# Low-rank attention: queries of two heads in one product, spread over the partition halves by DMAs

### Which function is being tuned?

```python
latent = jnp.einsum('bnh,rh->bnr', hidden_states, basis_w)            # rank 64
centered = head_residual - jnp.mean(head_residual, axis=0, keepdims=True)
head_mats = core[None] / float(nh) + centered                          # 12 heads, 64 x 64
scores = jnp.einsum('bnr,hrs,bms->bhnm', latent, head_mats, latent) / math.sqrt(float(r))
probs = jax.nn.softmax(scores, axis=-1)
ctx = jnp.einsum('bhnm,bhmd->bhnd', probs, v)                          # v = hidden @ value_w.T + value_b
h = h + ctx                                                            # then layernorm, router, experts
```

### What was edited?

A query product now holds the matrices of two heads side by side, so the lower half of the result is head 2k and the upper half is head 2k + 1. ScalarE copies it to a staging tile `q_couple` (two buffers), VectorE writes the remainders of both heads into the columns of head 2k of `q_lo`. SyncE then issues five SBUF-to-SBUF DMAs per couple: four spread the staged halves to both halves of `q_hi`, one brings the remainder of head 2k + 1 to the lower half. The maxima of a head are sent only after that remainder has landed, as they go into a row that the remainder overwrites. On VectorE the steps within a head are reordered (value bias first in slot 7, statistics and norms spread over slots, the second norm moved from the next image but one into slots 10 and 11), and the reciprocals, products and additions that were made in two row tiles (98 and 128 rows) are made in one of 128. The load of the raw expert weights moves from ahead of the loop to behind image 0's body on SyncE's queue. A few semaphores are merged.

```diff
-PAIRS_BEFORE = {1: 0, 4: 4, 8: 9}
-PAIRS_AFTER = {1: 1, 2: 2, 3: 3, 4: 5, 5: 6, 6: 7, 7: 8, 8: 10, 9: 11, 10: 12, 11: 13}
+PAIRS_BEFORE = {4: 3, 8: 8, 10: 11}
+PAIRS_AFTER = {1: 0, 2: 1, 3: 2, 4: 4, 5: 5, 6: 6, 7: 7, 8: 9, 9: 10, 10: 12, 11: 13}
+COUPLES = HEADS // 2
+COUPLE_SLOT = {0: 0, 1: 1, 3: 2, 5: 3, 7: 4, 9: 5}
+PAIR_COUPLE = [(h - 1) // 2 for h in PAIR_HEAD]
+        def spread(i, k, each):
+            return each * (COUPLES // 2 * i + k // 2 + 1)
...
+            def spread_couple(i, p, k):
+                a, b = 2 * k, 2 * k + 1
+                sp.wait_ge(q_hi_ready, COUPLES * i + k + 1)
+                for h, rows in ((a, slice(0, RANK)), (b, slice(RANK, 128))):
+                    for to in (slice(0, RANK), slice(RANK, 128)):
+                        sp.dma_start(q_hi[to, p, head(h)].bitcast(F32), q_couple[rows, k % 2, :].bitcast(F32)).then_inc(q_hi_in[k % 2], 16)
+                sp.wait_ge(q_lo_ready, COUPLES * i + k + 1)
+                sp.nop(nofuse=True)
+                if not isinstance(i, int) or i > 0 or k > 0:
+                    sp.wait_ge(q_lo_in, 16 * (COUPLES * i + k))
+                sp.dma_start(q_lo[0:RANK, p, head(b)].bitcast(F32), q_lo[RANK:128, p, head(a)].bitcast(F32)).then_inc(q_lo_in, 16)
             def send_maxima(i, p, part):
                 a, b = MAX_PARTS[part]
+                last = min(COUPLES - 1, (b * 128 - 1) // (2 * N))
+                sp.wait_ge(q_lo_in, 16 * (COUPLES * i + last + 1))
...
             def body(i, p, front, prep, post, place, send):   # SyncE
+                if front:
+                    spread_couple(i + 1, 1 - p, 0)
                 if post:
                     send_maxima(i, p, 1)
...
+                if front:
+                    spread_couple(i + 1, 1 - p, 1)
                 if post:
                     send_maxima(i, p, 2)
+                if front:
+                    spread_couple(i + 1, 1 - p, 2)
+                    spread_couple(i + 1, 1 - p, 3)
+                if post:
                     store(i - 1, 1 - p)
                 if front:
                     send_maxima(i + 1, 1 - p, 0)
+                    spread_couple(i + 1, 1 - p, 4)
+                    spread_couple(i + 1, 1 - p, 5)
+                if isinstance(i, int) and i == 0:
+                    sp.dma_start(w1_raw[:, :, :], w1.rearrange("e (c p) h -> p (e c) h", p=128)).then_inc(w1_in, 16)
...
-            def query(i, p, h):                                # ScalarE
-                act.wait_ge(q_mm, HEADS * i + h + 1)
-                act.activation(q_hi[:, p, head(h)], ps_q[:, 0:N], ACT.Copy).then_inc(q_hi_ready, 1)
+            def query(i, k):
+                act.wait_ge(q_mm, COUPLES * i + k + 1)
+                if not isinstance(i, int) or i > 0 or k >= 2:
+                    act.wait_ge(q_hi_in[k % 2], spread(i, k - 2, 64))
+                act.activation(q_couple[:, k % 2, :], ps_q[:, 0:N], ACT.Copy).then_inc(q_hi_ready, 1)
...
-            def query(i, p, h):                                # VectorE
-                dve.wait_ge(q_hi_ready, HEADS * i + h + 1)
-                dve.tensor_tensor(q_lo[0:RANK, p, head(h)], ps_q[0:RANK, 0:N], q_hi[0:RANK, p, head(h)].bitcast(F32),
+            def query(i, p, k):
+                dve.wait_ge(q_hi_ready, COUPLES * i + k + 1)
+                dve.tensor_tensor(q_lo[:, p, head(2 * k)], ps_q[:, 0:N], q_couple[:, k % 2, :].bitcast(F32),
                                   ALU.subtract).then_inc(q_lo_ready, 1)
...
             def body(i, p, front, prep, post, place, send):   # VectorE
+                    if front and h == 7:
+                        value(i + 1, 1 - p, 1)
                     if post and h == 0:
                         maximum(i, p, LAST_PAIRS[0])
-                        if place:
-                            post_norm(i - 2, p)
                         maximum(i, p, LAST_PAIRS[1])
...
-                    if front and h == 7:
-                        value(i + 1, 1 - p, 1)
...
-            def query(i, p, h):                                # TensorE
+            def query(i, p, k):
...
-                pe.matmul(ps_q[:, 0:N], mats_lo[:, h, :, :].rearrange("p a s -> p (a s)"), lat_q[:, p, :], start=True, stop=False)
-                pe.matmul(ps_q[:, 0:N], mats_hi[:, h, :, :].rearrange("p a s -> p (a s)"), lat_q[:, p, :], start=False,
+                both = slice(2 * k, 2 * k + 2)
+                pe.matmul(ps_q[:, 0:N], mats_lo[:, both, :].rearrange("p a s -> p (a s)"), lat_q[:, p, :], start=True, stop=False)
+                pe.matmul(ps_q[:, 0:N], mats_hi[:, both, :].rearrange("p a s -> p (a s)"), lat_q[:, p, :], start=False,
                           stop=True).then_inc(q_mm, 1)
             def scores_by_query(i, p, j, first=False):
-                pe.wait_ge(q_hi_ready, HEADS * i + PAIR_HEAD[j])
+                k = PAIR_COUPLE[j]
+                pe.wait_ge(q_hi_in[k % 2], spread(i, k, 64))
...
                 if h == 0:                                     # scores_by_key
-                    pe.wait_ge(q_lo_ready, HEADS * (i + 1))
+                    pe.wait_ge(q_lo_ready, COUPLES * (i + 1))
+                    pe.wait_ge(q_lo_in, 16 * COUPLES * (i + 1))
```

More of the change, by code:

```diff
@@ L525 @@
 PICK_STEPS = {3: range(0, 2), 4: range(2, 7), 5: range(7, 11), 6: range(11, 15)}
+STATS_SLOT = {1: (0, 1), 2: (2,)}
+NORM_SLOT = {6: 0, 7: 1, 8: 2}
+POST_STATS_SLOT = {5: (0,), 6: (1, 2)}
+POST_NORM_SLOT = {10: (0,), 11: (1, 2)}
 RANK_COL, LOGIT_COL = 400, 448
@@ L585, in attention @@
         mean_mat = sb("mean_mat", [128, RANK])
-        mats_hi = sb("mats_hi", [128, HEADS, 2, RANK], F32R)
-        mats_lo = sb("mats_lo", [128, HEADS, 2, RANK], F32R)
+        mats_hi = sb("mats_hi", [128, HEADS, RANK], F32R)
+        mats_lo = sb("mats_lo", [128, HEADS, RANK], F32R)
         h_front = sb("h_front", [128, 2, NTILES, DIM])
@@ L601, in attention @@
         values = sb("values", [KEYS, 2, 3, HEADS, 32])
+        q_couple = sb("q_couple", [128, 2, N], F32R)
         q_hi = sb("q_hi", [128, 2, CHUNKS_S * 128], F32R)
@@ L671, in attention @@
         q_lo_ready = sem("q_lo_ready")
+        q_hi_in = [sem(f"q_hi_in{i}") for i in range(2)]
+        q_lo_in = sem("q_lo_in")
         s_mm = sem("s_mm")
@@ L762, in prologue @@
                     load(h_back, i, i, back_in)
+                for k in range(COUPLES):
+                    spread_couple(0, 0, k)
+                for part in range(3):
+                    send_maxima(0, 0, part)
+            def spread_couple(i, p, k):
[9 more added lines that the diff above has]
+                sp.dma_start(q_lo[0:RANK, p, head(b)].bitcast(F32), q_lo[RANK:128, p, head(a)].bitcast(F32)).then_inc(q_lo_in, 16)
             def send_maxima(i, p, part):
                 a, b = MAX_PARTS[part]
+                last = min(COUPLES - 1, (b * 128 - 1) // (2 * N))
+                sp.wait_ge(q_lo_in, 16 * (COUPLES * i + last + 1))
+                sp.nop(nofuse=True)
                 sp.wait_ge(max_rows_ready, 3 * i + part + 1)
@@ L787, in body @@
                     send_maxima(i + 1, 1 - p, 0)
+                    spread_couple(i + 1, 1 - p, 4)
+                    spread_couple(i + 1, 1 - p, 5)
+                if isinstance(i, int) and i == 0:
+                    sp.dma_start(w1_raw[:, :, :], w1.rearrange("e (c p) h -> p (e c) h", p=128)).then_inc(w1_in, 16)
             def store(i, p):
[L791 removed]
+                sp.wait_ge(h2_ready, GROUPS * (i + 1))
                 sp.dma_start(h2_dram[bass.ds(i, 1), 0:2 * PTILE, :].rearrange("a (t p) d -> p (a t) d", t=2),
@@ L804, in epilogue @@
                     sp.wait_ge(h2_out[p], 32 * IMAGES // 2)
-            run(sp, prologue2, body, epilogue)
+            run(sp, prologue, body, epilogue)
         @block.gpsimd
@@ L863, in places_of @@
                 pool.wait_ge(route, PICKED * (i + 1))
-                pool.wait_ge(inverse_ready, i + 1)
+                pool.wait_ge(sums_ready, 2 * (i + 1))
                 step(pool.tensor_tensor(share[:, :, :], expo[:, :, :], summed[:, :, :].to_broadcast([128, NTILES, EXPERTS]), ALU.mult))
@@ L907, in residual_add @@
                     pool.wait_ge(back_in[p], of_pair(i, p, 32))
-                pool.wait_ge(scaled_ready, 2 * (GROUPS * i + g + 1))
+                pool.wait_ge(scaled_ready, GROUPS * i + g + 1)
                 pool.nop(nofuse=True)
[L910 to L913, removed]
+                at = h_back[:, p, :, g * GROUP * HEAD_DIM:(g + 1) * GROUP * HEAD_DIM]
+                pool.tensor_tensor(at, at, scaled[:, (GROUPS * p + g) % 2, :, :, :].rearrange("p t b e -> p t (b e)"),
+                                   ALU.add).then_inc(h2_ready, 1)
             def prologue():
                 keep_latents(0, 0)
-                pool.wait_ge(order_ready, 4)
+                pool.wait_ge(one_row, 8)
             def body(i, p, front, prep, post, place, send):
@@ L1031, in prologue @@
                 act.wait_ge(mat_step, 3)
-                act.activation(mats_hi[:, :, :, :],
```

(127 more changed lines are left out.)

12 lines of the change are left out of this document (removed).

### What does the profiler show before the change?

One profiled execution on the slowest core, in us unless ns is written; L12 is line 12 of the kernel. 1 busy time (PEld: TensorE's weight loads), 2 busy tenths in 40 slices (PEclk: granted clock), 3 DMA queues, 4 the chain that ended last, 5 costly groups with the idle time before them and its releaser, 6 DMA issues. The chain is left out here.

```text
span 1324.1 us, 26709 instructions
## 1 busy us (share of the span) xinstructions
PE 1046.5 (79%) x7564; PEld 880.2 (66%) x7565; DVE 825.0 (62%) x2280; ACT 614.7 (46%) x1273; POOL 360.7 (27%) x705
## 2 busy tenths in 40 slices
PE   1659883799999999999999999716999999999400
PEld 1559882577777777777787777515878888788300
DVE  3569996567677676777777776417445444445355
ACT  0157871256566565555665665405344444444100
POOL 2112212000133332233333333552222222222322
PEclk9878996599899998999999999857899999999755
DMA  8450005000011110111111000106111111111187
GB/s 189 87 157 18 21 20 161 1 9 17 24 40 32 39 32 23 31 38 38 38 30 38 28 25 21 52 31 164 52 55 56 54 56 56 52 57 39 43 228 218
DMA packets 79461, 78.40 MB, mean 59 GB/s; under 512 B 11583, under 2 KB 70260, under 8 KB 79408
## 3 DMA queue, kind: packets, MB, share of 16 engines
q1 hardware_dynamic: 60494, 51.04, 14.8%
q0 software_dynamic: 11008, 20.76, 5.1%
q10 hardware_dynamic: 7906, 5.94, 1.8%
HBM read 49.53 MB, written 28.51 MB: 59 GB/s over the span
## 5 line engine op out<-in xcount | busy, mean ns | idle before, releaser
L1164 DVE TENSOR_REDUCE row_max<-ps_s 128x2 f32<-128x648 f32 x248 | 200.3, 808 | 80.2 <-PE ps_s L1440 76.5
L999 ACT ACTIVATE probs<-ps_t 108x512 f32<-108x512 f32 (+1 forms) x384 | 201.7, 575 | 21.2 <-PE ps_t L1465 13.7
L1464 PE MATMUL ps_t<-q_lo,lat_one 128*108 128x324 f32 (+2 forms) x768 | 198.1, 294 | 3.4 <-DMA q_lo<-max_rows 1.9
L1465 PE MATMUL ps_t<-q_hi,lat_t 128*108 128x324 f32 (+2 forms) x768 | 192.3, 291 | 0.0
L1774 POOL DMA_INDIRECT results<-result,goal_int x88 | 86.6, 984 | 248.1 <-DVE result L1915 221.3
L1158 DVE TENSOR_TENSOR q_lo<-ps_q,q_hi 64x324 fp32r<-64x324 f32 x192 | 92.9, 484 | 85.2 <-ACT q_hi L991 84.9
L912 POOL TENSOR_TENSOR h_back<-h_back,scaled 98x128 f32<-98x128 f32 x96 | 35.3, 388 | 403.4 <-DVE scaled L1183 266.9
L1464 PEld LDWEIGHTS ps_t<-q_lo,lat_one 128*108 128x108 f32 x768 | 137.9, 180 | 7.2 <-issue 4.6
L1465 PEld LDWEIGHTS ps_t<-q_hi,lat_t 128*108 128x108 f32 x768 | 138.2, 180 | 0.0
L1440 PE MATMUL ps_s<-lat_q,q_hi 128*128 128x324 f32 x481 | 128.8, 347 | 7.5 <-DVE row_max L1164 7.5
L991 ACT ACTIVATE q_hi<-ps_q 128x324 fp32r<-128x324 f32 x192 | 84.4, 440 | 102.9 <-PE ps_q L1428 99.6
(11 more groups left out here) (267 smaller groups left out, 2418.8 us busy)
## 6 DMA issues: line engine op xcount, KB each, us to landing
lines<-in_x SPq DMA_DIRECT2D x8, 1176.0 KB
rows<-rows_by_expert SPq DMA_DIRECT2D x88, 96.5 KB, 1.9
part<-results SPq DMA_DIRECT2D x32, 147.0 KB
w_raw<-in_L_ffn_w SPq DMA_DIRECT2D x1, 3072.0 KB, 13.5
w_raw<-in_L_ffn_w SPq DMA_DIRECT2D x2, 1536.0 KB, 13.4
part<-results SPq DMA_DIRECT2D x16, 192.0 KB
h<-tok SPq DMA_DIRECT2D x28, 84.0 KB
h_front<-h SPq DMA_DIRECT2D x16, 147.0 KB
```

The costliest lines, as they stand in the source:

```text
L999: act.activation(probs[:, slot, a:b], ps_t[0:KEYS, a:b], ACT.Exp, scale=SCORE_SCALE).then_inc(probs_ready, 1)
L1164: dve.tensor_reduce(row_max[:, p, 2 * j:2 * j + chunks], src[:, :].rearrange("p (c m) -> p c m", c=2)[:, 0:chunks, 0:N], AX, ALU.max).then ...
L1464: pe.matmul(ps_t[0:KEYS, a:b], lat_one[:, p, keys], q_lo[:, p, queries], start=True, stop=False)
L1465: mm = pe.matmul(ps_t[0:KEYS, a:b], lat_t[:, p, keys], q_hi[:, p, queries], start=False, stop=True)
```

### How fast was the old version?

| what | value |
|---|---|
| median of three runs | 1326.12 us (1324.88 to 1328.04) |
| profiled execution | 1325.78 us, its span 1324.1 us |
| TensorE busy in the span | 1046.5 us (79%), 7564 products |
| VectorE, ScalarE, GpSimd busy in the span | 825.0, 614.7, 360.7 us |
| from 600 to 700 us: TensorE, VectorE, ScalarE, GpSimd | 91.60, 75.30, 59.52, 33.25 us; granted clock 0.98 |
| from 700 to 800 us: TensorE, VectorE, ScalarE, GpSimd | 93.89, 72.04, 61.67, 37.54 us; granted clock 0.98 |
| from 240 to 270 us (first queries and maxima): TensorE, VectorE | 23.15, 18.75 us of 30; granted clock 0.64 |

### Did it help?

Change in run time: -2.3%.

The changed kernel took 1296.2 us (median; 1293.52 to 1298.03), the kernel before 1325.75 us (1324.88 to 1328.04): ratio 0.9773, 95% interval 0.9751 to 0.9795. It gained 30 us where 64 were forecast, and 1296.2 lies above the range.

What follows compares the result with a forecast made beforehand. The prediction took TensorE to bound the attention stage and summed 1326 - 63 (couples) - 25 (value bias) + 10 (copy waits) + 14 (first image and moved load) = 1262 us, 8 in 10 between 1236 and 1292.

Steps and rivals of the forecast that it cites:

- 63 us gained by couples: Attention loop: twelve heads become six couples, halving query products; 4.2 us less TensorE time per image, 63 us over 15 images.
- the earlier value bias: VectorE's slot: value bias ahead of maximum, statistics and norms removes most of TensorE's 2.4 us wait; 1.7 us an image, 25 us.
- 10 lost to the copies: Attention loop: five copies per couple mostly hidden, as the first maximum stands 5 to 6 us behind its query; 10 us new waits.
- the first image and the moved load: Image 0 cannot hide its copies, and expert weights load ahead of the next copies on the same queue; 14 us together.
- bound by TensorE: Attention stage: TensorE sets the pace, busy 91.60 and 93.89 us of two 100 us stretches, waiting little except for value bias.
- the strongest rival: Five copies landing one behind another make each couple's maxima 1.5 us late, 9 us an image; about 1386 us, slower 0.10.
- the next step: Forecast's cost for image 0's unhidden copies and the expert weights' load between images 0 and 1: 14 us together.

### Why was the prediction right in direction and wrong in size?

**The main cause of the 30 us is the place of one VectorE step, not the couples.** Moving the second part of the value bias to the head of slot 7, and nothing else, took the kernel before from 1329.6 to 1284.5 us on the same chips; putting only that step back into the changed kernel made it 1337.0 us, against 1296.2 with it. Everything else in the change together costs 7 us by runs side by side (1337.0 against 1329.6), or 12 us across two sets of runs (1296.2 against 1284.5).

The forecast's sum was 63 us gained by couples and 25 by the earlier value bias, 10 lost to the copies and 14 to the first image and the moved load, 64 in all. Measured, the change without its couples gained 38 us (1327.8 to 1289.4), and the couples with their copies lost some 7 of them again (1296.2), though by little more than the runs scatter. The direction came out right through the smaller of the two gains, which was larger than forecast; as far as the couples go, that was luck.

- **That the attention loop is bound by TensorE, and waits there for the value bias: right.** TensorE was busy 539.74 of the 583.8 us of the loop before, and its largest wait, for the value bias, came to 34.5 us over 15 images.
- **That the earlier value bias returns 25 us: right in kind, too small.** Alone it returned 26.3 us of waits and 16.25 us more of TensorE's busy time. After a wait of 2.39 us the granted clock was 0.50, 1.2 GHz, for 6.8 us, and nine of the 15 waits were followed by a stretch at 0.50; the mean clock of the loop was 0.97 before and 1.00 with the step moved. This clock term was missing. The Trainium skill's page "TensorE: Matmul & The Clock Gate" (Part 1) says that activity releases the throttle and idleness brings it back. The traces agree: 0.50 behind these waits, 1.00 over the loop where they are 0.6 us. In the full change the wait fell only to 1.1 us per image, 14.8 us in all.
- **That six query products fewer give 4.2 us per image, 63 us: the step that failed.** It added the busy times of two products, 385 and 317 ns. Products overlap: in a stream the trace has mostly 0.15 us between their starts. Halving the query products took 20.2 us of busy time, counted without overlap, out of the loop (524.75 us with one head per product, 504.51 us with two), and not 63; issuing each couple's pair a second time, in a kernel without the copies, added 20 us to the whole time (1287.9 to 1308.1). The Trainium skill's page "Perfetto Trace Analysis" (Identifying the Most-Contended Engine) says that matmul busy % is not a good measure of how close TensorE is to its roofline, because pipelined instructions look smaller in the trace. Here it misleads too, but the other way: a product looks longer, 0.31 us, than the 0.15 us to the next start.
- **That the copies, spread by DMA over the partition halves, are hidden but for 10 us: wrong in the waits.** TensorE waited 29.8 us in the loop for them, 6.7 of which belong to the next step. SyncE takes 0.6 us to issue each, 2.4 us for the four of a couple, and the forecast counted only bytes and one landing of 1.9 us. Eight copies of half the rows made the kernel 196 us slower at the same bytes. So the strongest rival, copies that come one behind another, was the right mechanism at a smaller size: 22 waits for 90 couples, 2 us an image where it counted 9. In time they cost less than they show: without them the kernel took 8 us less, as waits for the maxima took their place.
- **That the first image and the moved load of the expert weights cost 14 us: about right.** The loop began 4.4 us later, and one wait of 6.7 us stands where the load held up SyncE's queue, with half clock (0.51 from 307.4 to 314.2 us) behind it.
- **What became of the halved products.** With one-head queries and everything else of the change the kernel took 1289.4 us; with couples and copies 1296.2; with couples and no copies 1287.9. The intervals of the first two overlap (0.9686 to 0.977 and 0.9751 to 0.9795), so that couples lose anything is not certain; that they gain nothing measurable is. The 20.2 us of busy time that they saved went into idle time of TensorE, 21.8 us more in the loop: waits for the copies, or, without these, for the maxima (28.6 us). The new plan puts two pairs of score chunks into one slot with one `ps_s` between them, which gives about 0.9 us of these in every image. The kernel without copies leaves out the spreading of `q_hi`, so it is no way to have the gain.

What stays open: how much the copies cost in the loop alone. Without them VectorE stood still for up to 2.9 us in four turns of the loop, with no releaser shown, which hides some 11 us of it and the half clock behind each. Of the 12.0 us between the two profiled spans 9.5 lie ahead of the loop, where the first image has nothing to hide its copies behind. The merged row tiles and the spread statistics and norms were not tried alone; the kernel with one-head queries, which has them, the moved load and the moved value bias, took 5 us more than the moved bias alone, at the edge of what the runs resolve.

### What carries over to other kernels?

Price a product in a stream by the distance to the next start in the timeline, not by its busy time, and price a wait of TensorE together with the granted clock of the stretch behind it. Before adding DMAs to a chain inside a loop, count the issues on the one queue at their own time each, and where a change mixes several parts, run the cheapest line of it by itself: here two lines moved alone gained 45 us, and the whole change 30.

### What was not expected of the hardware?

Waits of 2.4 us, inside a loop that keeps TensorE over 90% busy, were followed by half clock: 0.50 from 353.70 to 360.50 and again from 394.60 to 398.00 us, and behind nine of the 15 waits for the value bias in all. With the waits at 0.6 us the loop's mean clock was 1.00.

An issue on SyncE's queue was held up behind a large transfer. SyncE in the timeline of the changed kernel, with the expert weights (3 MB) issued at 293.89 us:

```profile
293.89 0.59 SPq L833 DMA_DIRECT2D w_raw<-in_L_ffn_w  x1
294.53 7.26 SPq L757 DMA_DIRECT2D h_front<-h  x1
301.83 0.40 SPq L759 DMA_DIRECT2D h_front<-in_txt  x1
302.28 3.03 SPq L787 DMA_DIRECT2D q_hi<-q_couple  x4
```

The next issue took 7.26 us in place of 0.4, and the copies behind it gave TensorE its longest wait, 6.67 us. In the five other kernels with the load in this place the same issue took 6.9 to 8.2 us; that the transfer itself holds the queue is inferred from this.
